# A decoder's front: the two sigmoids' reciprocal as a power of minus one on GpSimd instead of Ln and Exp on ScalarE, with new issue orders

### What is the reference?

```python
def min_gru(x, Wg, bg, Wv, bv, Wd, bd):
    g = linear(x, Wg, bg)
    v = linear(x, Wv, bv)
    d = linear(x, Wd, bd)
    x_scan = jax.nn.sigmoid(g) * jnp.tanh(v)
    a = 0.001 + 0.998 * jax.nn.sigmoid(d)
    ...
    _, h = jax.lax.associative_scan(comb, (a, x_scan), axis=1)
    return h

def glu_ffn(x, Wgate, Wup, Wout):
    return linear(jax.nn.silu(linear(x, Wgate)) * linear(x, Wup), Wout)

x = x + min_gru(rmsnorm(x, w_rms_mix), Wg, bg, Wv, bv, Wd, bd)
x = x + sliding_attn(rmsnorm(x, w_rms_attn), Wqkv, Wo)
x = x + glu_ffn(rmsnorm(x, w_rms_ffn), Wgate, Wup, Wout)
...
x = _layernorm(x + _L0_xattn_ref(x, ctx_768, mask_BxS2_bf1, ...), axis=-1)
```

### What does the change do?

After ACT's exp(-x), DVE now adds 1 and clamps in its one instruction, and POOL raises the result to the power of -1, with a broadcast column of -1 as the second operand of a `tensor_tensor`. The Ln and the second Exp on ACT are gone, and with them the stages `gdvL` and `gateL`; POOL gets a stage `gateS`, and its `gdvS` begins with a power. DVE's product with the gate waits for POOL. The four strings of `ORDER` are all new; each is shown by its first row before and after.

```diff
--- before.py
+++ after.py
@@ -119,43 +119,43 @@
 
 ORDER = {
     "pool": (
-        "0101303021011223232301011022233300011100011122323322323301010122332300011010011122323322323300111023"
...
+        "0120130301013123222301011001223232330001110001112232332233230101001122323233000110100111223323232323"
...
     ),
     "pe": (
-        "0101303001002110211000111010203121010312031210323100211232203010313101220123320023213031231203201313"
...
+        "0101330000102110211030011110020121010312031210323100122132203013013102120123023023213031231230203113"
...
     ),
     "act": (
-        "0100311030012311200211002031110221330102012310031100112223302031312232031032101230302201330212103310"
...
+        "0101330001211020311002011102231301012230301100121223030231312233101020123030220133011220133122023300"
...
     ),
     "dve": (
-        "0011300102110203112010312203010311220013130021123003121223330220133221033022013132012303102311200321"
...
+        "0103103010121020110210312203100311220013130021132030121223330220133210233022031132012303102311200231"
...
     ),
 }
 
@@ -249,6 +249,7 @@
         eps6 = sb("eps6", [P, 1])
         eps5 = sb("eps5", [P, 1])
         one = sb("one", [P, 1])
+        minus = sb("minus", [P, 1])
         nb_gdv = sb("nb_gdv", [P, 3])
 
 
@@ -574,10 +575,10 @@
 
         ph = Part(sem, "a", FRONT_LANES,
             ["rms1", "gdv", "rms2", *s_pe, "sWo", "rms3", "gate", "up", "down", "ln1v", *x_pe, "xWo", "ln2v"],
-            ["rms1l", "rms1", "gE", "dE", "vE", "gdvL", "gdvS", "rms2l", "rms2", *s_act, "sAT", "rms3l", "rms3",
-             "gateE", "gateL", "gateS", "ln1sq", "ln1l", "ln1r", *x_act, "xAT", "ln2sq", "ln2l", "ln2r"],
+            ["rms1l", "rms1", "gE", "dE", "vE", "rms2l", "rms2", *s_act, "sAT", "rms3l", "rms3",
+             "gateE", "ln1sq", "ln1l", "ln1r", *x_act, "xAT", "ln2sq", "ln2l", "ln2r"],
             ["gdvM", "scan", *s_dve, "x2", "gateM", "silu", "hidden", "ln1", *x_dve, "xsum", "top"],
-            ["sq1", "xn1", "th", "a", "xs", "x1", "sq2", "xn2", "sq3", "xr", "xn3", "mask", "ln2"])
+            ["sq1", "xn1", "gdvS", "th", "a", "xs", "x1", "sq2", "xn2", "sq3", "xr", "xn3", "mask", "gateS", "ln2"])
         ph.ctx_loaded = [sem(f"context_loaded{s}") for s in range(FRONT_LANES)]
         qh = Part(sem, "q", LANES, ["h"], ["xr", "up", "xq"], ["top"], ["none"])
         LEVELS = 6
@@ -616,9 +617,9 @@
         CROSS = ["x" + stage[1:] for stage in SELF if stage[1] != "M"]
         STAGES = {
             "pe": ["rms1", "gdv", "rms2", "skv", "sq", *SELF, "sWo", "rms3", "gate", "up", "down", "ln1v", "xkv", "xq", *CROSS, "xWo", "ln2v"],
-            "act": ["rms1", "gdv", "gdvL", "rms2", "sq", "skv", *SELF, "rms3", "gate", "gateL", "ln1", "ln1v", "xq", "xkv", *CROSS, "ln2", "ln2v"],
+            "act": ["rms1", "gdv", "rms2", "sq", "skv", *SELF, "rms3", "gate", "ln1", "ln1v", "xq", "xkv", *CROSS, "ln2", "ln2v"],
             "dve": ["gdvM", "gdvS", "skv", *SELF, "sWo", "gateM", "silu", "up", "ln1v", "xkv", *CROSS, "xWo", "ln2v"],
-            "pool": ["load", "rms1", "gdvS", "xs", "rms2", "sWo", "rms3", "mask", "ln2v"],
+            "pool": ["load", "rms1", "gdvS", "xs", "rms2", "sWo", "rms3", "mask", "gateS", "ln2v"],
         }
         for engine, without in (("pe", ("S1", "S3", "norm")), ("act", ("M0", "M2", "S0", "S1", "S2", "S3", "OT", "norm")), ("dve", ("M0", "M2", "P0", "P1", "P2", "P3", "PV", "OT", "AT"))):
             STAGES[engine] = [stage for stage in STAGES[engine] if not (stage[0] in "sx" and stage[1:] in without)]
@@ -632,13 +633,6 @@
             act.wait_ge(act_did[s], AC.upto(it, name + "l"))
             last = name + "r" if name[:2] == "ln" else name
             act.activation(n.rstd[:, :], n.rstd[:, :], ACT.Exp, scale=-0.5).then_inc(act_did[s], AC.step(s, last))
-
-        def front_sigmoid(act, it, s, name, cols):
-
-            n = front[s]
-            act.activation(n.l[:, cols], n.e[:, cols], ACT.Ln, bias=one[:, 0:1]).then_inc(act_did[s], AC.step(s, name + "L"))
-            act.wait_ge(act_did[s], AC.upto(it, name + "L"))
-            act.activation(n.sg[:, cols], n.l[:, cols], ACT.Exp, scale=-1.0).then_inc(act_did[s], AC.step(s, name + "S"))
 
         def load_weights(eng, weights, counter):
             for dst, name in weights:
@@ -702,7 +696,9 @@
                         then(pool.tensor_tensor(n.xn[:, :], n.x0[:, :], n.rstd[:, :], ALU.mult), "xn1")
                     elif stage == "gdvS":
 
-                        pool.wait_ge(act_did[s], AC.upto(it, "gdvS"))
+                        pool.wait_ge(dve_did[s], DV.upto(it, "gdvM"))
+                        then(pool.tensor_tensor(n.sg[:, 0:3 * P], n.e[:, 0:3 * P], minus[:, 0:1].broadcast_to([P, 3 * P]), ALU.pow), "gdvS")
+                        pool.wait_ge(pool_did[s], PO.upto(it, "gdvS"))
                         then(pool.tensor_scalar(n.h[:, 0:P], n.sg[:, 2 * P:3 * P], 2.0, -1.0, ALU.mult, ALU.add), "th")
                         then(pool.tensor_scalar(n.h[:, P:2 * P], n.sg[:, P:2 * P], 0.998, 0.001, ALU.mult, ALU.add), "a")
                         pool.wait_ge(pool_did[s], PO.upto(it, "th"))
@@ -726,6 +722,10 @@
 
                         pool.wait_ge(act_did[s], AC.upto(it, "rms3"))
                         then(pool.tensor_tensor(n.xn[:, :], n.x2[:, :], n.rstd[:, :], ALU.mult), "xn3")
+                    elif stage == "gateS":
+
+                        pool.wait_ge(dve_did[s], DV.upto(it, "gateM"))
+                        then(pool.tensor_tensor(n.sg[:, :], n.e[:, :], minus[:, 0:1].broadcast_to([P, 4 * P]), ALU.pow), "gateS")
                     elif stage == "mask":
 
                         pool.wait_ge(ph.ctx_loaded[s], 32 * (it + 1))
@@ -736,6 +736,7 @@
                         pool.wait_ge(act_did[s], AC.upto(it, "ln2r"))
                         then(pool.tensor_tensor(x2_all[:, it * FRONT_LANES + s, :], n.x2[:, :], n.rstd[:, :], ALU.mult), "ln2")
 
+                pool.memset(minus[:, :], -1.0)
                 for n in front:
                     last = pool.memset(n.V[:, :], 0.0)
                 last.then_inc(pool_set, 1)
@@ -827,15 +828,9 @@
                         for j, (name, scale) in enumerate((("gE", -1.0), ("dE", -1.0), ("vE", -2.0))):
                             act.activation(n.e[:, j * P:(j + 1) * P], b[1][:, (j + 1) * P:(j + 2) * P], ACT.Exp, scale=scale, bias=nb_gdv[:, j:j + 1])\
                                 .then_inc(act_did[s], AC.step(s, name))
-                    elif stage == "gdvL":
-                        act.wait_ge(dve_did[s], DV.upto(it, "gdvM"))
-                        front_sigmoid(act, it, s, "gdv", slice(0, 3 * P))
                     elif stage == "gate":
                         act.wait_ge(pe_did[s], PE.upto(it, "gate"))
                         act.activation(n.e[:, :], b[1][:, :], ACT.Exp, scale=-1.0).then_inc(act_did[s], AC.step(s, "gateE"))
-                    elif stage == "gateL":
-                        act.wait_ge(dve_did[s], DV.upto(it, "gateM"))
-                        front_sigmoid(act, it, s, "gate", slice(0, 4 * P))
                     elif stage == "ln1":
                         act.wait_ge(pe_did[s], PE.upto(it, "down"))
                         act.activation(n.sq[:, :], b[1][:, 0:P], ACT.Square).then_inc(act_did[s], AC.step(s, "ln1sq"))
@@ -880,10 +875,10 @@
                             dve.tensor_scalar(w[:, :, :], w[:, :, :], w_rms[:, 2:3], None, ALU.mult).then_inc(w_folded, 1)
                     if stage == "gdvM":
                         dve.wait_ge(act_did[s], AC.upto(it, "vE"))
-                        then(dve.tensor_scalar(n.e[:, 0:3 * P], n.e[:, 0:3 * P], HIGH, None, ALU.min), "gdvM")
+                        then(dve.tensor_scalar(n.e[:, 0:3 * P], n.e[:, 0:3 * P], 1.0, HIGH, ALU.add, ALU.min), "gdvM")
                     elif stage == "gateM":
                         dve.wait_ge(act_did[s], AC.upto(it, "gateE"))
-                        then(dve.tensor_scalar(n.e[:, :], n.e[:, :], HIGH, None, ALU.min), "gateM")
+                        then(dve.tensor_scalar(n.e[:, :], n.e[:, :], 1.0, HIGH, ALU.add, ALU.min), "gateM")
                     elif stage == "gdvS":
                         dve.wait_ge(pool_did[s], PO.upto(it, "xs"))
                         then(dve.tensor_tensor_scan(n.h[:, 3 * P:4 * P], n.h[:, P:2 * P], n.h[:, 2 * P:3 * P], 0.0, ALU.mult, ALU.add), "scan")
@@ -891,7 +886,7 @@
                         dve.wait_ge(pe_did[s], PE.upto(it, "sWo"))
                         then(dve.tensor_tensor(n.x2[:, :], b[1][:, 0:P], n.xg[:, :], ALU.add), "x2")
                     elif stage == "silu":
-                        dve.wait_ge(act_did[s], AC.upto(it, "gateS"))
+                        dve.wait_ge(pool_did[s], PO.upto(it, "gateS"))
                         then(dve.tensor_tensor(n.h[:, :], b[1][:, :], n.sg[:, :], ALU.mult), "silu")
                     elif stage == "up":
                         dve.wait_ge(dve_did[s], DV.upto(it, "silu"))
```

(48 more changed lines are left out.)

### What does the profiler show before the change?

How to read it: one execution, slowest core, us unless ns; L and a number is a source line. 1 busy time by engine, 2 the same in 40 slices (tenths; PEclk the granted TensorE clock), 3 DMA queues, 4 the chain that set the end, 5 groups by cost and what they waited for, 6 DMA issues and landing times. The chain is left out here.

```text
span 932.2 us, 24384 instructions; the slowest of 8 cores (927.5 to 932.2 us)
## 1 busy us (share of the span) xinstructions
PE 868.4 (93%) x10203; PEld 623.9 (67%) x10203; DVE 675.9 (73%) x1353; ACT 578.4 (62%) x1461; POOL 215.0 (23%) x458
## 2 busy tenths in 40 slices
PE   5999999999999999999999999999759999999977
PEld 4677577667767767776776776677415767667654
DVE  2897988879777778977878787797676364746525
ACT  4657756675776677577567757755756545647423
POOL 4312321341142133114123312411100312021300
PEclk9999999999999999999999999999978999999979
DMA  4700000000000000000000000000000000000000
GB/s 106 222 13 9 2 4 13 11 4 12 11 2 4 13 10 4 13 11 2 8 12 7 4 13 10 2 1 1 7 0 1 4 6 6 4 6 3 4 2 6
DMA packets 21582, 13.26 MB, mean 14 GB/s; under 512 B 9440, under 2 KB 19744, under 8 KB 21472
## 3 DMA queue, kind: packets, MB, share of 16 engines
q1 hardware_dynamic: 21472, 11.70, 4.9%
HBM read 11.43 MB, written 0.26 MB: 13 GB/s over the span
## 5 line engine op out<-in xcount | busy, mean ns | idle before, releaser
L464 DVE TENSOR_REDUCE m_front<-banks 128x4 f32<-128x512 f32 x256 | 175.0, 684 | 34.0 <-PE banks L395 24.2
L444 ACT ACTIVATE PT_front<-banks 128x512 f32<-128x512 f32 x256 | 146.1, 594 | 63.7 <-PE banks L408 62.8
L466 DVE TENSOR_TENSOR zels_front<-banks,m_front 128x512 f32<-128x512 f32 x256 | 177.0, 691 | 8.8
L408 PE MATMUL banks<-ident,zels_front 128*128 128x128 f32 x1024 | 150.5, 278 | 2.5 <-DVE zels_front L466 1.9
L408 PEld LDWEIGHTS banks<-ident,zels_front 128*128 128x128 f32 x1024 | 114.0, 141 | 45.5 <-DVE zels_front L466 25.1
L395 PE MATMUL banks<-Kbd_front,qT_front 32*128 32x512 f32 x512 | 132.2, 637 | 6.8 <-ACT PT_front L444 5.2
L631 ACT ACTIVATE rstd_front<-banks,eps 128x128 f32<-128x128 f32 x160 | 58.8, 367 | 49.0 <-PE banks L775 16.9
L1225 POOL TENSOR_TENSOR PT<-zels,unit 128x512 f32<-128x512 f32 x24 | 31.1, 1296 | 184.7 <-ACT zels L1588 167.0
L417 PE MATMUL banks<-PT_front,V_front 128*32 128x128 f32 x2048 | 69.5, 276 | 1.1 <-ACT PT_front L444 0.7
L417 PEld LDWEIGHTS banks<-PT_front,V_front 128*32 128x32 f32 x2048 | 51.5, 109 | 14.1 <-ACT PT_front L444 8.3
L395 PEld LDWEIGHTS banks<-Kbd_front,qT_front 32*128 32x128 f32 x512 | 36.9, 183 | 32.4 <-issue 16.2
(11 more groups left out here) (311 smaller groups left out, 1796.3 us busy)
## 6 DMA issues: line engine op xcount, KB each, us to landing
x_front<-in_xT_dram SPq DMA_DIRECT2D x32, 64.0 KB, 2.6
ctxT_front<-in_ctxT_dram SPq DMA_DIRECT2D x32, 48.0 KB, 1.8
mask_u_front<-in_key_mask_dram SPq DMA_DIRECT2D x32, 16.0 KB, 3.1
x_all<-in_w_r_dram SPq DMA_DIRECT2D x2, 256.0 KB, 10.8
w_q<-in_w_q_dram SPq DMA_DIRECT2D x1, 512.0 KB, 5.5
w_k<-in_w_k_dram SPq DMA_DIRECT2D x1, 512.0 KB, 6.8
w_v<-in_w_v_dram SPq DMA_DIRECT2D x1, 512.0 KB, 7.5
w_o_t<-in_w_o_t_dram SPq DMA_DIRECT2D x1, 512.0 KB, 8.2
```

Source lines behind the costliest of these rows:

```text
L408: last = xp(n.bank[at % 2][:, j * P:(j + 1) * P], n.zels[:, at, j * P:(j + 1) * P], ident[:, :])
L444: act.activation(n.PT[:, unit_at(s, u), :], n.bank[u % 2][:, :], ACT.Exp, scale=-1.0).then_inc(ph.act[s], ph.AC.step(s, f"{t}PT{u}"))
L464: dve.tensor_reduce(top, scores, AX_X, ALU.min).then_inc(ph.dve[s], ph.DV.step(s, f"{t}max{u}"))
L466: dve.tensor_tensor(n.zels[:, u, :].rearrange("p (h k) -> p h k", h=HU), scores, top.unsqueeze(2).broadcast_to([P, HU, P]), ALU.subtract). ...
```

### How fast was the old version?

| | us |
|---|---|
| median of 3 runs | 935.29 (934.91 to 937.33) |
| the profiled execution | 934.0, slowest core's span 932.2 |
| PE busy in that span | 868.4 (93%) |
| DVE busy | 675.9 (73%) |
| ACT busy | 578.4 (62%) |
| POOL busy | 215.0 (23%) |

### What happened to the run time?

New time over old: 5.883, so slower.

The changed kernel takes 5500.3 us (median of 4 runs, 5494.5 to 5509.8) against 936.0 us for the kernel before in the same runs: 5.883 times as long, 95% interval 5.872 to 5.895. The difference is 4564 us.

A forecast was written before the change was run, and what follows sets the result against it. The prediction took PE to bound the front, with some 18 us idle; a third of that, 6 us, less about 1 us for the longer chain at fill and drain gave 935.3 - 5 = 930.3 us, range 920 to 943 us.

The forecast's parts named there:

- The price of a power: On POOL in the front: a power costs what a product does, 1.3 or 1.0 us, some 74 us in all.
- The way to the other side: POOL's power at four times a product, 5.2 and 4.1 us, lengthens each lane's chain: 28 us more, about 958 us.
- rule for the risk: In each lane's chain: 8 rounds, each with about half of the 6.9 us excess unhidden, would add 28 us.
- the milder form: POOL's power in the front at twice a product: the kernel would end near 937 us.
- PE as the bound: In the front PE is busy 95 to 98.6 of every 100 us; only its idle, some 18 us, can be gained.
- The relief of ACT: In the front: ACT, rid of 79.5 us, serves other work sooner: 6 us gained, less about 1 for the longer chain.

### Why was the prediction wrong?

The main cause is the price of a power on POOL. The change puts 64 of them into the front, 81.9 us each over 512 columns and 61.5 us over 384, which is 4590.6 us of one engine's time. The kernel went from 936.0 to 5500.3 us. With a product in the place of each power, and every other part of the change kept (the sigmoids are then constants), it took 935.6 us, no different from the kernel before. POOL, busy for 215 us before, was busy for 4801.6 us and set the time.

**The price of a power: the step that failed.** The prediction took for it the price of an ordinary `tensor_tensor`, 1.3 us over 512 columns and 1.0 us over 384 (it called the 512-column row a product; that instruction is an addition), and so gave POOL 74 us of new work. It got 4590.6 us, 62 times that. The argument was that the page had no row for a power and that a product was the nearest row. But a row of an addition or a product gives no bound for another operation. The two widths give the slope: (81.94 - 61.53) us over 128 columns is 159 ns a column, with only about 0.3 us left over at width zero if the line holds down to there; the product that stood in for the power has (1040 - 826) ns over 128, or 1.7 ns a column. The power's slope is about 95 times the product's. A full tile as exponent left the powers at 61.7 and 82.2 us, and one to the power of one in place of the real values left them at 61.5 and 81.9 us, so neither the operand's form nor the numbers make the price.

The Trainium skill, in "GPSIMD Engine Reference", section "Elementwise — side-by-side cycle accounting", gives 4497 ns for GpSimd's `tensor_tensor` addition of 2048 columns, which is 2.2 ns a column. By that a 512-column power at the additions' pace would be an estimated 1.1 us. The trace agrees in size for the product (1.04 us); the power of the same instruction form took 81.9 us, and the measurement decides.

**The way to the other side: named, and sized far too small.** The prediction did name a dear power as the strongest risk, but at four times a product, 958 us. The factor was 62. Its rule for the risk failed too. It put the excess of one gate and one recurrence into a lane's chain once in each of 8 rounds, with half of it hidden. With the measured prices the excess is 80.6 + 60.5 = 141.1 us, and the rule gives 930.3 + 8 x 70.6 = 1495 us, not 5500. (By the same rule the milder form, twice a product, comes to 939.5 us and not to the 937 us given.) All 32 batches share one POOL, so the excess counts 32 times, which is 4515 us, however well the lanes overlap one another.

And on balance nothing of it was hidden. When the recurrence's powers alone were replaced by products, 1942 us of POOL's work went and 1970.6 us of the time. POOL had become the bound: in the first 5210 us it was busy for 4767 us. Even orders that kept it busy all the time could have won back only the other 443 us. PE did work for 251 us under the 64 powers, and stood for the rest of their 4591 us. Each engine takes the lanes' stages in a fixed string. PE stood for 2300 us before a lane's last feed-forward product, which needs the gate's power, with the other lanes' stages behind it in its string, and for 949 us before the mean of a square that POOL had to make behind a power, 59.3 us in the case read. The four lanes hide waits of one or two microseconds in the kernel before. They have little to put under one of 60.

The sum closes. The changed kernel takes 4564.8 us more than the one with products. The exchange of the instructions on POOL accounts for 4590.6 - 32 x (0.83 + 1.04) = 4530.8 us. The other 34 us, 0.7%, show as idle time of POOL, 455 us up to DVE's last subtraction on attention scores in the front, against 420 us with products. Why POOL waits longer wasn't isolated. In the front PE has a clock of about 0.56, close to the lower level of 1.2 GHz, where it was 1.00 at 2.4 GHz before, and PE stands still for most of each power. With the gate's powers alone the clock was 0.60 and POOL's idle time 429 us, so the clock alone doesn't give the size.

**PE as the bound, and how little it leaves: right for the kernel before.** PE was busy for 604 of 620 us there. With products in place of the powers, PE stays the bound at 607 of 620 us.

**The relief of ACT, put at 6 us less 1: found on most cores, not in the time.** With products in place of the powers, ACT was busy 64 us less in 620 us. PE's idle time there fell by 3.6 us, and on core 7 DVE's last subtraction on attention scores in the front started 5.1 us earlier. In ten executions the median core took 926.9 us, against 931.0 us for the kernel before: 4 us, close to the 5 us forecast. But the time is that of the slowest core, 935.55 against 935.34 us, ratio 1.0002 (0.9987 to 1.0017). In each of the ten executions the slowest core had a mean PE clock of 0.976 to 0.980, the lowest or nearly the lowest of the eight. In the profiled one, two cores had 0.59 to 0.61 of the full PE clock between 640 and 660 us, where core 6 had 1.00 before, and they ended 6 to 10 us behind the other six. That the fall of the clock takes the gain away agrees with all ten, but no run tested it. So even with a power at the price of a product, the forecast of 930.3 us would have been 5 us too low. The new orders and the lighter ACT weren't timed apart from each other.

### What carries over to other kernels?

The price of an operation that has no row in the profile is not that of its neighbour with the same engine, form and shape: on POOL a power cost 159 ns a column and a product 1.7. Before work is moved to an engine because it is idle, time one such instruction by itself at two widths. If that can't be done, work out the price at which the engine itself becomes the bound, and say how sure it is that the unknown price lies below. Here POOL was idle for 479 of the first 660 us before, so 64 powers of more than 7.5 us each on average could not fit even if every one was hidden. And work on an engine that all lanes share is counted once for each batch, not once for each round of lanes.

### What did the runs show of the hardware?

- POOL's power takes about 159 ns for each column of 128 partitions, from 384 and 512 columns, with at most 0.2% between the shortest and the longest of 32 equal ones. Only f32 was run. It was the same for 1 to the power of 1 and for an exponent of -1, and within 0.3% for an exponent read from one column or from a full tile.
- POOL's product with a step-zero column as second operand took 826 ns over 384 columns and 1040 ns over 512; the addition behind the front, on operands in another layout, took 1287 to 1296 ns.
- PE, left idle for most of every power, had a granted clock of 0.53 to 0.56 in all seven that were read, close to the level of 1.2 GHz. Behind the front it was back at 0.95 (5230 to 5495 us).
